# Attention scores in four 32-column tiles, and exponentials over three and four PSUM banks

## The edit

Scores of one head and key tile are computed as four matmuls of 32 keys, each into its own 32 PSUM partitions. The 128 pairs of key tile and head (units) of a block are dealt in 40 groups of four or three, each with one exponential over three or four banks. Even groups lie in banks 0 to 3, odd ones in banks 4 to 6, and the sums in bank 7. The exponentials go to a ring of 14 units. Products of a key tile follow when all its four units have been taken. Queries are no longer loaded for the whole group: each block's 512 columns are loaded to one of two buffers, with addresses that the program knows in advance, and the loop over blocks is unrolled twice. The diff is cut to its core.

```diff
-NGRP = KT * GH // 2
-RING = 3
+UNITS = KT * GH
+SIZES = (4, 3, 3, 3, 4, 3, 3, 3, 3, 3) * 4
+NGRP = len(SIZES)
+FIRST = tuple(sum(SIZES[:n]) for n in range(NGRP))
+RINGS = (0, 4, 7, 11)
+RING = 14
+ACC = 7
+AHEAD = 4
...
-            def load_queries(g, cols, done):
+            def load_queries(g, qb, j):
+                cols = bass.ds(qb * CH, CH)
                 for b in range(NPROD):
-                    sp.dma_start(q_sb[g % 2][b * DK:(b + 1) * DK, :, cols], head_rows(qp_d, Q_PART[b], g, cols)).then_inc(done, 16)
+                    sp.dma_start(q_sb[j][b * DK:(b + 1) * DK], head_rows(qp_d, Q_PART[b], g, cols)).then_inc(q_in[j], 16)
+                sp.dma_start(q_sb[j][SROW:QKROWS], sh_d[:, g * GH:(g + 1) * GH, cols]).then_inc(q_in[j], 16)
...
+            def scored(gg, qb):
+                sp.wait_ge(sc_s, (qb + gg * NC) * NGRP + NGRP)
+
+            def blocks(gg, g):
+                with sp.Fori(0, NC // 2 - 1) as it:
+                    for j in range(2):
+                        scored(gg, it * 2 + j)
+                        load_queries(g, it * 2 + (j + 2), j)
+                        store_block(gg, g, it * 2 + j)
+                for j in range(2):
+                    scored(gg, NC - 2 + j)
+                    load_queries(g + 1, j, j)
+                    store_block(gg, g, NC - 2 + j)
...
-            def products(u, par, t):
+            def scores(n, par, j):
+
+                for i in range(SIZES[n]):
+                    t, h = divmod(FIRST[n] + i, GH)
+                    for c in range(P // VW):
+                        keys = slice(t * P + c * VW, t * P + (c + 1) * VW)
+                        mm = pe.matmul(ps[VW * c:VW * (c + 1), bank_of(n) + i, :], k_sb[par][0:QKROWS, h, keys],
+                                       q_sb[j][0:QKROWS, h, :], start=True, stop=True)
+                mm.then_inc(sc_s, 1)
+
+            def products(par, t):
 
                 for h in range(GH):
-                    if h % 2 == 0:
-                        pe.wait_ge(exp_s, u * NGRP + (2 * t + h // 2 + 1 + 4))
-                    mm = pe.matmul(ps[VW * h:VW * (h + 1), 6, :], v_sb[par][:, t, h * VW:(h + 1) * VW], prob[:, t % RING, h, :],
+                    mm = pe.matmul(ps[VW * h:VW * (h + 1), ACC, :], v_sb[par][:, t, h * VW:(h + 1) * VW], prob[:, place(t * GH + h), :],
                                    start=(t == 0), stop=(t == KT - 1))
                 mm.then_inc(pv_s, 1)
 
-            def block_of_queries(qb, gg, par, first):
-
-                u = qb + gg * NC
-                for t in range(KT):
-                    if t == KT1:
+            def block_of_queries(u, loaded, gg, par, j, after):
+
+                pe.wait_ge(q_in[j], loaded)
+                for n in range(NGRP):
+                    if tile_of(n) >= KT1 and (n == 0 or tile_of(n - 1) < KT1):
                         pe.wait_ge(kv_rest_in[par], (gg // 2 + 1) * 16 * (NPROD + 1))
-                    for half in range(2):
-                        n = 2 * t + half
-                        pe.wait_ge(exp_s, u * NGRP + (slot_free(n) + 4))
-                        for i in range(2):
-                            mm = pe.matmul(ps[:, 2 * slot(n) + i, :], k_sb[par][0:QKROWS, 2 * half + i, t * P:(t + 1) * P],
-                                           q_sb[par][0:QKROWS, 2 * half + i, bass.ds(qb * CH, CH)], start=True, stop=True)
-                        mm.then_inc(sc_s, 1)
-                    if t == 0 and not first:
-                        products(u - 1, par, KT - 1)
-                    if t == 1:
-                        pe.wait_ge(v_in[par], (gg // 2 + 1) * 16)
-                        pe.wait_ge(o_s, u + 1)
-                    if t >= 1:
-                        products(u, par, t - 1)
+                    pe.wait_ge(exp_s, u * NGRP + (n - 1 + AHEAD))
+                    scores(n, par, j)
+                    if n >= 2 or after:
+                        for t in tiles_done(n - 2):
+                            if t == 0:
+                                pe.wait_ge(v_in[par], (gg // 2 + 1) * 16)
+                                pe.wait_ge(o_s, u + 1)
+                            products(par, t % KT)
+
+            def last_products(gg, par):
+                pe.wait_ge(exp_s, (gg + 1) * NC * NGRP + AHEAD)
+                for n in (NGRP - 2, NGRP - 1):
+                    for t in tiles_done(n):
+                        products(par, t)
 
             def attention(run):
                 for g in range(NG):
                     gg, par = run * NG + g, g % 2
-                    pe.wait_ge(grp_in[par], (gg // 2 + 1) * 16 * (2 * NPROD + 2))
-                    block_of_queries(0, gg, par, first=True)
-                    pe.wait_ge(q_rest_in[par], (gg // 2 + 1) * 16 * NPROD)
-                    with pe.Fori(1, NC) as qb:
-                        block_of_queries(qb, gg, par, first=False)
-                    products((gg + 1) * NC - 1, par, KT - 1)
+                    pe.wait_ge(grp_in[par], (gg // 2 + 1) * 16 * (NPROD + 1))
+                    for j in range(2):
+                        block_of_queries(gg * NC + j, (gg * (NC // 2) + 1) * Q_IN, gg, par, j, after=j == 1)
+                    with pe.Fori(1, NC // 2) as it:
+                        for j in range(2):
+                            block_of_queries(it * 2 + (gg * NC + j), it * Q_IN + (gg * (NC // 2) + 1) * Q_IN, gg, par, j, after=True)
+                    last_products(gg, par)
...
-                            t, half = divmod(n, 2)
                             act.wait_ge(sc_s, u * NGRP + (n + 1))
-                            if half == 0:
-                                act.wait_ge(pv_s, u * KT + (last_use(t) + 1 + 3))
-                            act.activation(prob[:, t % RING, 2 * half:2 * half + 2, :], ps[:, 2 * slot(n):2 * slot(n) + 2, :],
+                            act.wait_ge(pv_s, u * KT + (room_free(n) + 1 + 3))
+                            ring, bank = RINGS[n % 4], bank_of(n)
+                            act.activation(prob[:, ring:ring + SIZES[n], :], ps[:, bank:bank + SIZES[n], :],
                                            ACT.Exp, scale=DK ** -0.5).then_inc(exp_s, 1)
...
-                        dve.tensor_copy(o_sb, ps[:, 6, :]).then_inc(o_s, 1)
+                        dve.tensor_copy(o_sb, ps[:, ACC, :]).then_inc(o_s, 1)
...
-def slot(n):
-
-    return 1 if n == NGRP - 1 else n % 3
-
-
-def slot_free(n):
-
-    return {0: -3, 1: 0, 2: -1, NGRP - 1: NGRP - 2}.get(n, n - 2)
-
-
-def last_use(t):
-
-    return t - RING if t >= RING else max(x - KT for x in range(KT) if x % RING == t)
+def bank_of(n):
+
+    return 4 * (n % 2)
+
+
+def tile_of(n):
+
+    return (FIRST[n] + SIZES[n] - 1) // GH
+
+
+def place(unit):
+
+    n = max(i for i in range(NGRP) if FIRST[i] <= unit)
+    return RINGS[n % 4] + unit - FIRST[n]
+
+
+def tiles_done(n):
+
+    before, now = (FIRST[n] - UNITS, FIRST[n] + SIZES[n] - UNITS) if n < 0 else (FIRST[n], FIRST[n] + SIZES[n])
+    return range(before // GH, now // GH)
+
+
+def room_free(n):
+
+    return tile_of(n - 4) if n >= 4 else tile_of(n - 4 + NGRP) - KT
```

More of the change, by code:

```diff
@@ L59 @@
 Q_OUT = 16 * 3 * KH
+Q_IN = 16 * (NPROD + 1)
 SLACK = 1.0 + 1.0 / 64
@@ L159, in build @@
         onerow = room[32:32 + 3 * GH, at_dz1:at_dz1 + T // 2].bitcast(BF16)
-        FIRST_GROUP = GH * T + KT * GH * VW + RING * GH * CH + 2 * CH
+        FIRST_GROUP = GH * T // 2 + KT * GH * VW + GH * CH + RING * CH + 2 * CH
         used[0] = keep
@@ L178, in build @@
         parts_q = [[take([KH, CH], BF16) for _ in range(3)] for _ in range(2)]
-        k_sb, q_sb, v_sb = ([None, None] for _ in range(3))
+        k_sb, v_sb = ([None, None] for _ in range(2))
         starts = []
@@ L184, in build @@
             starts.append(used[0])
-            k_sb[par], q_sb[par], v_sb[par] = take([GH, T], BF16), take([GH, T], BF16), take([KT, GH * VW])
+            k_sb[par], v_sb[par] = take([GH, T], BF16), take([KT, GH * VW])
             if par == 0:
-                prob = take([RING, GH, CH])
+                q_sb = two([GH, CH], BF16)
+                prob = take([RING, CH])
                 o_sb, r_sb = take([CH]), take([CH])
         assert starts[1] == FIRST_GROUP
-        used[0] = GH * T
+        used[0] = starts[1]
+        q_all = take([GH, T], BF16)
         top = take([GH])
@@ L198, in build @@
         a_rn = [take([2, KH, CH]) for _ in range(GC)]
-        used[0] = GH * T
+        used[0] = GH * T // 2
         g_x = [take([ST, D]) for _ in range(GC)]
@@ L222, in both @@
             return [sem(f"{name}_{j}") for j in range(n)]
-        x_in, q_out, cq_in, cx_in, c_stored, ck_out, cq_out, grp_in, v_in, kv_rest_in, q_rest_in = (both(n) for n in (
-            "x_in", "q_out", "c_queries_in", "c_x_in", "x2_stored", "kv_out", "q_out_parts", "group_in", "values_in", "kv_rest_in", "queries_rest_in"))
+        x_in, q_out, cq_in, cx_in, c_stored, ck_out, cq_out, grp_in, v_in, kv_rest_in, q_in = (both(n) for n in (
```

(27 more changed lines are left out.)

## The computation

```python
q = _rope(split_heads(x @ Wq + bq), pos_offset=0)
k = _rope(split_heads(x @ Wk + bk), pos_offset=0)
v = split_heads(x @ Wv + bv)
scores = jnp.einsum('bhqd,bhkd->bhqk', q, k) / np.sqrt(D_K).astype(np.float32)
probs = jax.nn.softmax(scores, axis=-1)
attn = jnp.einsum('bhqk,bhkd->bhqd', probs, v)
```

## Where the time went without the edit

| what | value |
|---|---|
| median of 3 timed runs | 3075.67 us (3075.19 to 3078.28) |
| the profiled execution's span | 3076.2 us |
| TensorE matmul busy | 2861.8 us, 93% |
| ScalarE busy | 2194.6 us, 71% |
| ScalarE busy, exponentials (L942), 2048 instructions | 1982.7 us |
| TensorE scores (L747), 4096 matmuls | 1071.3 us |
| TensorE products (L733), 8192 matmuls | 1096.2 us |
| chain that ended last: ScalarE / issue / TensorE | 33% / 30% / 25% |

### Its profile

The page is one execution under the profiler, slowest core; times in us unless marked ns, Lnnn a source line. Parts: engine busy times, 40 slices in busy tenths (PEclk is TensorE's granted clock), DMA queues, the critical chain, the costliest instruction groups (busy, mean ns, idle before and its releaser), DMA issues.

```text
span 3076.2 us, 42424 instructions
## 1 busy us (share of the span) xinstructions
PE 2861.8 (93%) x14892; PEld 934.4 (30%) x14892; DVE 809.8 (26%) x1721; ACT 2194.6 (71%) x2321; POOL 177.1 (6%) x86
## 2 busy tenths in 40 slices
PE   6999796979787999999999999999999999999987
PEld 3555443434341222222222222222222222222236
DVE  4555566666670100001000010001000010000127
ACT  2333102121117999999999999999999999999961
POOL 2111003020211000000000000000000000000011
PEclk9999898989898999999999999999999999999999
DMA  3000103030238700000800000440000000002012
GB/s 112 27 27 27 41 14 110 15 108 27 82 45 166 102 6 3 3 3 12 111 4 3 3 7 3 58 62 3 7 3 3 3 5 6 3 3 85 7 46 95
DMA packets 88930, 112.14 MB, mean 36 GB/s; under 512 B 10038, under 2 KB 65732, under 8 KB 88772
## 3 DMA queue, kind: packets, MB, share of 16 engines
q1 hardware_dynamic: 87554, 110.20, 16.5%
q10 hardware_dynamic: 1302, 1.05, 0.1%
HBM read 68.78 MB, written 42.43 MB: 36 GB/s over the span
## 4 chain that ended last, share of the span: by engine, by line
ACT 33%; issue 30%; PE 25%; DVE 9%; ACTq 1%; DMA 1%; SPq 0%; DVEq 0%; POOL 0%; POOLq 0%
ACT room L942 32%; PE ps L520 6%; PE ps L665 6%; PE ps L747 3%; PE ps L733 3%; PE ps L594 2%; PE ps L501 2%; DVE room L1244 1%; ACTq L939 1%; PE ps L634 1%; ACT room L815 1%; DVE room L1043 1%; DVE room L1087 1%; PE ps L794 1%; DVE ln_stats L1022 1%
## 5 line engine op out<-in xcount | busy, mean ns | idle before, releaser
L942 ACT ACTIVATE room<-ps 128x1024 f32<-128x1024 f32 x2048 | 1982.7, 1021 | 64.3 <-PE ps L747 31.2
L747 PE MATMUL ps<-room 99*128 (+1 forms) x4096 | 1071.3, 382 | 29.6 <-DMA room<-shift_rows 23.9
L733 PE MATMUL ps<-room 128*32 128x512 f32 x8192 | 1096.2, 605 | 0.0
L747 PEld LDWEIGHTS ps<-room 99*128 99x128 bf16 x4096 | 314.3, 98 | 1143.2 <-ACT room L942 823.3
L1296 DVE COPY room<-ps 128x512 f32<-128x512 f32 x32 | 22.1, 691 | 1883.4 <-PE ps L733 1883.4
L815 ACT ACTIVATE room<-ps 128x1024 f32<-128x1024 f32 (+2 forms) x81 | 74.3, 932 | 558.3 <-PE ps L501 530.4
L520 PE MATMUL ps<-room 128*128 128x512 f32 x640 | 305.9, 635 | 49.5 <-DVE room L1180 27.8
L733 PEld LDWEIGHTS ps<-room 128*32 128x32 f32 x8192 | 164.8, 108 | 435.0 <-ACT room L942 396.7
L665 PE MATMUL ps<-room 128*128 128x512 f32 x512 | 227.3, 601 | 8.4 <-DVE room L1229 8.4
L520 PEld LDWEIGHTS ps<-room 128*128 128x128 f32 x640 | 128.3, 205 | 211.4 <-issue 178.4
L501 PE MATMUL ps<-ident,room 128*128 128x128 f32 (+2 forms) x650 | 101.1, 308 | 90.4 <-DVE room L1043 48.3
(11 more groups left out here) (125 smaller groups left out, 1029.5 us busy)
## 6 DMA issues: line engine op xcount, KB each, us to landing
room<-q_parts SPq DMA_DIRECT2D x24, 448.0 KB, 19.5
room<-k_parts SPq DMA_DIRECT2D x24, 384.0 KB
room<-in_L_attn_x SPq DMA_DIRECT2D x16, 512.0 KB, 4.0
v_scratch<-room SPq DMA_DIRECT2D x8, 1024.0 KB, 4.5
room<-v_scratch SPq DMA_DIRECT2D x8, 1024.0 KB, 22.4
attn_scratch<-room SPq DMA_DIRECT2D x256, 32.0 KB, 1.6
room<-attn_scratch SPq DMA_DIRECT2D x16, 512.0 KB, 7.6
k_parts<-room SPq DMA_DIRECT2D x48, 128.0 KB, 3.1
```

What stands on the lines that cost most here:

```text
L733: mm = pe.matmul(ps[VW * h:VW * (h + 1), 6, :], v_sb[par][:, t, h * VW:(h + 1) * VW], prob[:, t % RING, h, :], start=(t == 0), stop=(t == ...
L747: mm = pe.matmul(ps[:, 2 * slot(n) + i, :], k_sb[par][0:QKROWS, 2 * half + i, t * P:(t + 1) * P], q_sb[par][0:QKROWS, 2 * half + i, bass.d ...
L942: act.activation(prob[:, t % RING, 2 * half:2 * half + 2, :], ps[:, 2 * slot(n):2 * slot(n) + 2, :], ACT.Exp, scale=DK ** -0.5).then_inc(e ...
```

## Forecast, written ahead of the run

Attention's 32 blocks had ScalarE and TensorE both nearly full; after the change ScalarE would hold the pace. 63.4 - 2.7 - 1.5 = 59.2 us a block, 134 us less in all, gave 2942 us, range 2890 to 3010.

## Measured

Change in run time: -2.8%.

The changed kernel takes 2993.54 us (median of 4 runs, 2992.84 to 2994.45), the kernel before 3076.98 us (4 runs, 3075.19 to 3079.24) beside it: a ratio of 0.9723, 95% interval 0.9709 to 0.9736, or 83.4 us less. That is faster, inside the range of 2890 to 3010 us, but 52 us above the predicted 2942 us.

What follows compares the result with a forecast made beforehand.

Steps and rivals of the forecast that it cites:

- the turns on TensorE: In attention, turns between full-width scores and 32-column products, about 0.1 us each, would go: 1.75 us a tile instead of 1.97.
- The strongest way to slower: Per key tile, 16 small loads and matmuls would not overlap: 2.18 us a tile, kernel about 3280 us; slower had chance 0.12.
- The saving by fewer exponentials: On ScalarE in attention, 40 instead of 64 exponentials a block, at 0.115 us per instruction, would save 2.7 us a block.
- The waits for TensorE: ScalarE's idle before exponentials, 64.3 us or 2.0 a block, was mostly short waits for TensorE; 1.5 a block would go.
- the sum: Over attention's 32 blocks, 63.4 - 2.7 - 1.5 = 59.2 us a block, so 32 x 4.2 = 134 us less: 2942 us.
- The queries' loads by block: In attention, loads of queries by block have a whole block's time and would stay off the path; no cost was counted.

## Afterwards

### Why the prediction was half right

**The main cause of the gain: the turns on TensorE.** Before the change TensorE went, for each tile of keys, from full-width 128-column score matmuls to products in 32-column tiles and back, and the two turns cost about 0.25 us of 1.97. With scores in 32-column tiles too, the trace shows 1.72 us a tile and no turn. The prediction said so and estimated 1.75 us. Two runs show it as the cause. With full-width scores put back and all else as changed, a block took 63.4 us, as before the change, and the kernel 3111.55 us, against 3078.0 us before the change and 2993.54 us changed. With only the tiles, and exponentials of 1024 columns as before, a block took 59.25 us and the kernel 3007.85 us, 70 of the 83 us gained. The Trainium skill states the mechanism (TensorEngine Tiling (Array Packing), Key Properties): "Changing tiling mode (not just tile) drains the TensorE". The trace agrees: where the mode changed, 0.99 us lay between starts that otherwise lie 0.86 us apart. What fills the turn, the matmuls that have to end or the weights that cannot be loaded ahead, no run separates.

**The rival that did not come.** The strongest way to slower was that 16 small weight loads and matmuls would not overlap. They do: 16 matmuls of 32 columns start and make way within 0.86 us, 0.215 us for the four that replace one, about as long as one full-width matmul took (0.22 us).

**The saving by fewer exponentials, mis-sized.** The prediction priced an exponential instruction at 0.115 us beyond its columns and expected 2.7 us a block from 24 fewer. It took the mean pitch, the distance from start to start, of 0.985 us as ScalarE's own, though part of it was waiting for TensorE. Once TensorE was quicker, the pitch of the same 1024 columns was 0.92 us, and the trace before the change had that already: there the pitch goes 0.92, 1.05, 0.92, 1.05 us. In the changed kernel single pitches are 1.34 us for 1536 columns and 1.77 for 2048, so some 0.07 us is paid per instruction. 40 instructions come to 32 x 1.34 + 8 x 1.77 = 57.0 us, but a block takes 58.45: the rest is the gap at its start and short waits for scores, probably since there are now two large buffers in place of three. From 59.25 to 58.45 us, the larger exponentials brought 0.8 us a block.

**The waits for TensorE, mis-sized the other way.** The prediction expected 1.5 us a block, out of 2.0 us of idle time; the tiles alone brought 4.1. The idle time was the wrong measure, twice. Of its 64.3 us, 15.45 stand before the first exponential of all, which no faster block shortens; and inside a block the wait was hidden, as every second exponential came 0.13 us late but only 0.03 us of that was idle, the rest a lost overlap with the exponential ahead. 32 of them a block come to 4 us, nearly all of the 4.1. That these two errors nearly cancel is luck, not insight: the block came to 58.45 us where 59.2 was forecast, 32 x 4.94 = 158 us of gain instead of 134, and these 24 us hid a third of what the next step left out.

**The step that failed: the sum took a block's gain 32 times and put nothing beside it.** Of those 158 us only 83.4 arrived. ScalarE's gaps of over 0.6 us after its first exponential sum to 69 us in the changed kernel and to 5 us before, where they were three changes of group of 1.76 us. They are of three kinds. At the eight jumps back of TensorE's loop over blocks of queries they come to 42 us; at the three changes of group to 3 x 2.97 = 9 us (with 32-column scores but exponentials of 1024 columns they were 1.68 us each, so it is the larger exponentials that lengthened them); amid the first block of three groups, with a gap of 1.5 us at the start, to 18 us. The difference of 64 us takes the 158 down to 94. Of the other 11 us, 3.4 lie outside attention: the stretch behind the last exponential took 107.4 us against 103.2, the one ahead of the first 0.8 us less. Some 7 us are shorter gaps within attention, not traced one by one.

The first kind is shown. With TensorE's blocks written out one after the other and nothing else altered, the kernel took 2950.68 us, 42.9 us less, and the eight stalls were gone. Its undisturbed blocks took 58.70 us instead of 58.45, some 8 us in all, and outside attention it was 3.5 us shorter, both for reasons that no run shows; so the jumps cost an estimated 42.9 + 8 - 3.5 = 47 us. The loop's two blocks are 3072 weight loads and matmuls, four times those of one block before, and TensorE stands idle for 2.1 to 3.5 us, once or twice after each jump, and waits for nothing that the profile names. Instruction fetches of 3.62 MB against 0.56 MB say that the body is fetched anew. That it is the fetching and not the jump shows with full-width scores, where the loop has half the loads and matmuls: four of its eight jumps stalled, in the two groups of heads whose loop fetched 0.33 MB each, and four did not, in the two that fetched 0.10 MB each. The Trainium skill has the rule (Runtime: NRT & Kernel Launch, Instruction fetch mechanics): code is prefetched in sequence, and a taken branch whose target is not held waits for a fetch. This case agrees with the rule. The Trainium skill's figure there, 2048 instructions held for TensorE, does not fit: the loop of 1536 loads and matmuls, in the run with full-width scores, was fetched again in two groups of four. Little else stands in such code: written out, the changed kernel fetched 0.79 MB for a group's eight blocks, 64 bytes for each load or matmul. A loop of 768, before the change, was not: 0.02 MB were fetched from 1072 to 1440 us, six blocks.

At six of the eight jumps the clock fell too. At the first, TensorE stood idle for 2.14 us, ran 12 matmuls and stood idle for 2.32 us again; the granted clock was 1.00 ahead of that and 0.50 from 1183 to 1189 us, and the matmuls ran at half pace. Behind those six ScalarE had a second gap of 0.8 to 1.1 us. Behind the other two, where the clock stayed at 1.00, it had none of over 0.6 us; the stretch around one of them:

```profile
1794.00:1800.00 6.00, 5.29 (x72) 2.01 (x76) 1.91 (x3) 4.38 (x3) 0.00 (x0) 1.00 0.21 55
```

That the clock alone makes the second gap is not shown, though: with full-width scores two stalls had second gaps of 1.37 and 1.10 us at a clock of 1.00.

The stalls amid a group's first block, 17 us without the gap at the start, are explained by argument only. They stand amid code that has no jump, in the groups in which SyncE loads the next group's keys and values just then; the last group, which loads none, has no such stall, and with full-width scores, half as many loads and matmuls, they were gone. That instruction fetches wait behind those loads fits all three, but no run moved the loads.

The queries' loads by block, which the prediction kept off the path, are off it: with them in place the written-out kernel has no gap where they run.

### What to carry to other kernels

Where two kinds of matmul alternate on TensorE, read the distance between their starts against their streaming time; what is left over is a turn, and it can be removed by giving both the same tiling, even at four times the instructions. When both engines look full, the mean pitch of either is an upper bound of its own cost: price an instruction from where nobody else can hold it. Idle time is no measure of waiting on an engine whose instructions overlap: a short wait eats the overlap first. Compare the distances of single starts. And when a change multiplies the instructions of a loop, count what its jump back will cost: the bytes that instruction fetches move while the loop runs tell whether its body is held.

### What the runs showed of the hardware that was not expected

- A jump back in TensorE's code cost 2.2 to 7.1 us of ScalarE's time at first, and behind six of eight jumps about a microsecond more, with a body of 3072 loads and matmuls. The first gap was alike within one group of heads and different between groups (5.57 and 5.40; 2.54 and 2.19; 2.80 and 2.53; 7.12 and 6.74 us), though every group does the same work. Each group has its own copy of the loop, so it may go with where the code lies; no run moved the code.
- With a body of 1536 the stall came in two groups of four and with it the fetched bytes (0.33 MB against 0.10 MB).
- Exponentials of 1024 columns that show 1.02 us each start 0.92 us apart when nothing holds them, and 1.05 us apart with 0.03 us of idle time when scores come late.
- With the tiles alone and exponentials over two banks, starts of scores lie among starts of products in TensorE's timeline, so both kinds ran side by side, by the program in different columns (the ends are modelled):

```profile
1701.23 0.60 PE L770 MATMUL ps<-room 128*32 128x512 f32 x2
1701.40 0.38 PE L761 MATMUL ps<-room 99*32 99x512 bf16 x2
1701.66 0.67 PE L770 MATMUL ps<-room 128*32 128x512 f32 x4
```
